# LoRA output as one float32r matmul of 81 stacked rows, with fewer angle operations, rope tables for two batches first, and masks in other places

## The edit

The LoRA output becomes one float32r matmul of 81 rows: three blocks of 17 rows (16 rows of h and a row of ones; 16 rows of B and the bias), which start at partitions 0, 32 and 64, hold high by high, high by low and low by high, and the rows between are zero. ScalarE and VectorE make these parts in `split_h` and `split_B`, into tiles that are free until the attention. The sine and cosine angles share one range reduction. The splits of x for batches 2 to 5 come ahead of the angles. The rope tables of batches 0 and 1 are made first, those of the others later, the last one (`cos_k`) inside the first step of attention. The masks of batches 0 to 3 are made two batches earlier in the prologue, and those of 4 to 7 at the end of the first step of attention. Angles, table weights and key positions now live in `wo_raw`, so that the first load of the output weights waits for all tables and all masks. The gather of the second cache page block is issued ahead of `rope_q1` and `rms_of`.

```diff
+            sp.dma_start(xT_b[B - 2], xT[B - 2]).then_inc(xT_in[B - 2], 16)
...
             sp.wait_ge(lin_done, B)
+            sp.wait_ge(table_step, TABLE_STEPS)
+            sp.wait_ge(masks_ready, B)
             sp.dma_start(wo_raw[:], wo[0]).then_inc(wo_in, 16)
...
             def lora_out(b):
-                if b == 0:
-                    pe.wait_ge(bias_in, 16 * NB)
-                    pe.wait_ge(ones_ready, 1)
-                pe.wait_ge(b_in[b % NB], 16 * (b // NB + 1))
-                pe.wait_ge(h_ready, b + 1)
-                pe.matmul(lin_bank[b], h_b[:, b % 4], b_b[b % NB], start=False, stop=True).then_inc(lin_done, 1)
+                pe.wait_ge(b_hi, 2 * (b + 1))
+                pe.wait_ge(b_lo, b + 1)
+                pe.wait_ge(h_hi, 2 * (b + 1))
+                pe.wait_ge(h_lo, b + 1)
+                pe.matmul(lin_bank[b], h_s[0:STACK, b % 4], b_s[b % 2][0:STACK], start=False, stop=True).then_inc(lin_done, 1)
...
-            def copy_h(b):
+            def split_h(b):
                 act.wait_ge(h_done, b + 1)
...
+                nc.scalar.mul(h_s[0:R, b % 4], h_bank[b][0:R, 0:P], LORA_SCALE).then_inc(h_hi, 1)
+                act.wait_ge(h_hi, 2 * b + 1)
+                nc.scalar.activation(h_s[PSIZE:PSIZE + R, b % 4], h_s[0:R, b % 4].bitcast(F32), ACT.Copy).then_inc(h_hi, 1)
+
+            def split_B(b):
...
+                nc.scalar.activation(b_s[b % 2][TOP], b_b[b % NB], ACT.Copy).then_inc(b_hi, 1)
+                nc.scalar.activation(b_s[b % 2][BOTTOM], b_b[b % NB], ACT.Copy).then_inc(b_hi, 1)
...
+            split_xT(2)
+            split_xT(3)
...
-            for b in range(B):
-                then(v.tensor_scalar(theta[:, b], invf_t, pos[:, b:b + 1], None, ALU.mult))
-            for b in range(2, EARLY):
-                split_xT(b)
-            for dst, quarter in ((sin_t, 0.0), (cos_t, 0.25)):
-                then(v.tensor_scalar(turns, theta, 1 / TWO_PI, quarter, ALU.mult, ALU.add))
-                then(v.tensor_scalar(turns, turns, ROUND, None, ALU.add))
-                then(v.tensor_scalar(turns, turns, -ROUND, None, ALU.add))
-                then(v.scalar_tensor_tensor(out=dst, in0=turns, scalar=-float(C1), in1=theta, op0=ALU.mult, op1=ALU.add))
-                then(v.scalar_tensor_tensor(out=dst, in0=turns, scalar=-float(C2), in1=dst, op0=ALU.mult, op1=ALU.add))
-                then(v.scalar_tensor_tensor(out=dst, in0=turns, scalar=-float(C3), in1=dst, op0=ALU.mult, op1=ALU.add))
-                then(v.tensor_scalar(dst, dst, quarter * TWO_PI, None, ALU.add))
-                then(v.tensor_scalar(dst, dst, PI_IN, -PI_IN, ALU.min, ALU.max))
+            then(v.tensor_tensor(theta, invf_t[:, None, :].to_broadcast([P, B, HALF]), pos[:, :, None].to_broadcast([P, B, HALF]), ALU.mult))
+            then(v.tensor_scalar(turns, theta, 1 / TWO_PI, None, ALU.mult))
+            then(v.tensor_scalar(turns, turns, ROUND, None, ALU.add))
+            then(v.tensor_scalar(turns, turns, -ROUND, None, ALU.add))
+            then(v.scalar_tensor_tensor(out=theta, in0=turns, scalar=-float(C1), in1=theta, op0=ALU.mult, op1=ALU.add))
+            then(v.scalar_tensor_tensor(out=theta, in0=turns, scalar=-float(C2), in1=theta, op0=ALU.mult, op1=ALU.add))
+            then(v.scalar_tensor_tensor(out=theta, in0=turns, scalar=-float(C3), in1=theta, op0=ALU.mult, op1=ALU.add))
+            then(v.tensor_scalar(turns, theta, float(np.pi / 2), -TWO_PI, ALU.is_gt, ALU.mult))
+            then(v.scalar_tensor_tensor(out=cos_t, in0=turns, scalar=float(np.pi / 2), in1=theta, op0=ALU.add, op1=ALU.add))
+            v.tensor_scalar(sin_t, theta, PI_IN, -PI_IN, ALU.min, ALU.max).then_inc(angle_step, 1)
+            v.tensor_scalar(cos_t, cos_t, PI_IN, -PI_IN, ALU.min, ALU.max).then_inc(angle_step, 1)
...
+            def split_h(b):
+                dve.wait_ge(h_hi, 2 * b + 1)
+                v.scalar_tensor_tensor(out=h_s[2 * PSIZE:2 * PSIZE + R, b % 4], in0=h_bank[b][0:R, 0:P], scalar=float(LORA_SCALE),
+                                       in1=h_s[0:R, b % 4].bitcast(F32), op0=ALU.mult, op1=ALU.subtract).then_inc(h_lo, 1)
+
+            def split_B(b):
+                dve.wait_ge(b_hi, 2 * b + 1)
+                low(b_s[b % 2][MIDDLE], b_b[b % NB], b_s[b % 2][TOP]).then_inc(b_lo, 1)
...
             def maximum(s, b, h):
...
+                if h == 0 and s in (0, B // 2):
+                    dve.wait_ge(masks_ready, s + B // 2)
...
+            split_xT(EARLY)
+            split_B(0)
+            split_h(0)
             for b in range(B - 1):
-                if EARLY <= b + 2 < B:
-                    split_xT(b + 2)
+                split_h(b + 1)
+                if b == 2:
+                    split_xT(EARLY + 1)
+                if b == B - 2:
+                    split_xT(B - 1)
                 if b:
                     split_x1(b - 1)
                 add_linear(b)
-                if b == 2:
+                split_B(b + 1)
+                if b == EARLY - 1:
+                    split_xT(B - 2)
                     split_wqkv(0)
+                if b == EARLY:
+                    masks(range(0, B // 2))
                 if b == B - 3:
                     cache_lo(0, 0)
-                    masks(range(0, B // 2))
                     rope_q2(0, 0)
...
             split_x1(B - 2)
-            masks(range(B // 2, B))
...
                         split_k(s + 1, bn)
+                    if first and b == 0:
+                        masks(range(B // 2, B))
                     if b == 0:
                         split_wo(g, (0, 1))
...
             split_wqkv(0)
+            gather_B(3)
             pool.wait_ge(sincos_ready, 2)
-            gather_B(3)
+            sin_table(sin_q, 0, 0, FIRST)
+            sin_table(sin_k, 1, 0, FIRST)
             gather_B(4)
+            cos_table(cos_q, 0, 0, FIRST)
+            cos_table(cos_k, 1, 0, FIRST)
+            split_v(0, 0)
+            gather_B(5)
             pool.wait_ge(wqkv_lo_dve, HALF_K)
-            rope_tables((cos_q, sin_q), qw_t, minus_w_t[:, 0], EARLY + 2)
-            gather_B(5)
-            rope_tables((cos_k, sin_k), kw_t, minus_w_t[:, 1], EARLY + 3)
-            split_v(0, 0)
+            sin_table(sin_q, 0, FIRST, B)
             gather_B(6)
+            sin_table(sin_k, 1, FIRST, B)
+            pool.wait_ge(lin_done, EARLY + 2)
+            gather(1)
+            gather_B(7)
             rope_q1(0, 0)
             pool.wait_ge(angles_ready, 1)
             rms_of(0, 0)
-            pool.wait_ge(lin_done, EARLY + 2)
-            gather(1)
-            gather_B(7)
+            cos_table(cos_q, 0, FIRST, B)
...
                     if project_next:
                         rms_of(s + 1, bn)
+                    if first and b == 0:
+                        cos_table(cos_k, 1, FIRST, B)
```

More of the change, by code:

```diff
@@ L60 @@
 PI_IN = 3.1415925
+STACK = 2 * PSIZE + R + 1
+FIRST = 2
 def cond_resid_kernel(nc, x, xT, WT, bias, lora_A, lora_B, wqkv, wo, kv, ident, rope_rows, keys, ints, out):
@@ L145, in cond_resid_kernel @@
         b_idx = sb("b_idx", [P, B], I32)
-        h_b = sb("h_b", [R + 1, 4, P])
+        h_s = sb("h_s", [P, 4, P], F32R)
         ones = sb("ones", [P, P])
@@ L150, in cond_resid_kernel @@
         NB = len(b_b)
+        b_s = [oT_hi, oT_lo]
+        TOP, MIDDLE, BOTTOM = slice(0, R + 1), slice(PSIZE, PSIZE + R + 1), slice(2 * PSIZE, 2 * PSIZE + R + 1)
         lw, lw_hi, lw_lo = wo_raw, wo_hi, wo_lo
@@ L155, in cond_resid_kernel @@
         flat = prob[:, :, :].rearrange("p h n -> p (h n)")
-        theta, turns, sin_t, cos_t = (flat[:, i * B * HALF:(i + 1) * B * HALF].rearrange("p (b n) -> p b n", b=B)
-                                      for i in range(4))
+        theta, turns = (flat[:, i * B * HALF:(i + 1) * B * HALF].rearrange("p (b n) -> p b n", b=B) for i in range(2))
+        sin_t, cos_t = (wo_raw[:, i].rearrange("p (b n) -> p b n", b=B) for i in (2, 3))
         a_b = flat[:, REP * HID:].rearrange("p (b t r) -> p b t r", b=B, t=KT)
@@ L163, in cond_resid_kernel @@
         places += [kv_raw[:, 1, 2 * i:2 * i + 2].rearrange("p t n -> p (t n)") for i in range(2)]
-        places += [flat[:, 0:HID], wqkv_raw[:, 0, 0:HID]]
+        places += [flat[:, 2 * HID:3 * HID], wqkv_raw[:, 0, 0:HID]]
         xT_b = [place.rearrange("p (t n) -> p t n", t=KT) for place in places]
         rows_t = qk[:, 0:HALF + 2 * D]
-        invf_t, qw_t, kw_t = rows_t[:, 0:HALF], rows_t[:, HALF:HALF + D], rows_t[:, HALF + D:HALF + 2 * D]
-        minus_w_t = qk[:, HALF + 2 * D:2 * HALF + 2 * D + HALF].rearrange("p (w n) -> p w n", n=HALF)
-        key_t = flat[:, B * HALF:B * HALF + L]
+        invf_t = rows_t[:, 0:HALF]
+        w_t = wo_raw[:, 1, 0:2 * D].rearrange("p (w n) -> p w n", w=2)
+        minus_w_t = wo_raw[:, 1, 2 * D:3 * D].rearrange("p (w n) -> p w n", w=2)
+        key_t = flat[:, 3 * HID:3 * HID + L]
         key_pos = wo_raw[:, 0]
@@ L181, in cond_resid_kernel @@
         bias_in = sem("bias_in")
```

(119 more changed lines are left out.)

5 lines of the change are left out of this document (1 added, 4 removed).

## The program it belongs to

```python
# layer 0, x: (8, 128, 512)
base_out = einsum('bti,oi->bto', x, W) + b
A = lora_As[adapter_mapping]; Bm = lora_Bs[adapter_mapping]      # rank R = 16
x = x + base_out + einsum('btr,bro->bto', einsum('bti,bir->btr', x, A), Bm) * 2.0
# layer 1: 32 query heads and 8 key heads of 128
q, k, v = x @ Wq.T, x @ Wk.T, x @ Wv.T
q = rope(rmsnorm(q, q_norm_w), pos); k = rope(rmsnorm(k, k_norm_w), pos)   # pos = cache_seqlens + token
scores = where(valid, einsum(q, concat(k_cache[block_table], k)) / sqrt(128), -1e30)
x = x + einsum(softmax(scores), concat(v_cache[block_table], v)) @ Wo.T
```

## The kernel as it stood

| | |
|---|---|
| time, median of 3 runs | 1166.21 us (1165.56 to 1173.15) |
| profiled execution | 1165.87 us, span 1164.0 us |
| TensorE matmul busy | 1151.6 us (99%) |
| VectorE busy | 926.0 us (80%) |
| ScalarE busy | 758.3 us (65%) |
| GpSimd busy | 700.0 us (60%) |
| chain that ended last | PE 95%, DVE 2%, DMA 1% |

### Profiler output for the unedited kernel

The page is one execution under the profiler, slowest core; times in us unless marked ns, Lnnn a source line. Parts: engine busy times, 40 slices in busy tenths (PEclk is TensorE's granted clock), DMA queues, the critical chain, the costliest instruction groups (busy, mean ns, idle before and its releaser), DMA issues.

```text
span 1164.0 us, 19770 instructions
## 1 busy us (share of the span) xinstructions
PE 1151.6 (99%) x6892; PEld 1016.9 (87%) x6892; DVE 926.0 (80%) x2309; ACT 758.3 (65%) x2017; POOL 700.0 (60%) x765
## 2 busy tenths in 40 slices
PE   8999999999999999999999999999999999999997
PEld 6688888888888888888888888888888888888886
DVE  7787778887888778878788778887788877887775
ACT  4366676666677567766667657666676665775663
POOL 6765567555765557556576556655675655755551
PEclk9999999999999999999999999999999999999999
DMA  7141102201022102120121110221021111011100
GB/s 238 63 170 37 37 19 91 73 19 37 25 85 73 38 22 88 39 72 19 37 91 55 37 37 19 91 73 36 20 78 51 55 37 37 19 37 55 43 22 28
DMA packets 16696, 64.17 MB, mean 55 GB/s; under 512 B 2131, under 2 KB 2387, under 8 KB 14550
## 3 DMA queue, kind: packets, MB, share of 16 engines
q0 software_dynamic: 9728, 34.08, 9.7%
q1 hardware_dynamic: 6726, 28.58, 6.6%
q10 hardware_dynamic: 144, 0.26, 0.1%
HBM read 60.82 MB, written 2.10 MB: 54 GB/s over the span
## 4 chain that ended last, share of the span: by engine, by line
PE 95%; DVE 2%; DMA 1%; ACT 0%; issue 0%; POOL 0%; POOLq 0%; SPq 0%; DVEq 0%; ACTq 0%
PE ps_r L274 13%; PE ps_r L276 13%; PE ps_r L275 13%; PE ps_s L420 12%; PE ps_s L274 7%; PE ps_s L276 6%; PE ps_s L275 6%; PE ps_o L274 6%; PE ps_o L276 6%; PE ps_o L275 6%; PE ps_r L382 2%; PE ps_r L389 2%; PE ps_r L394 1%; DMA kv_raw<-kv,idx 0%; DMA small_i<-ints 0%
## 5 line engine op out<-in xcount | busy, mean ns | idle before, releaser
L936 POOL TENSOR_SCALAR prob<-prob,inv_sum 128x640 f32<-128x640 f32 x256 | 247.7, 974 | 232.4 <-DVE inv_sum L827 232.4
L816 DVE CUSTOM_DVE_ANT_0 prob<-ps_s,mask 128x640 f32<-128x640 f32 x256 | 209.5, 818 | 169.3 <-PE ps_s L276 169.3
L579 ACT ACTIVATE prob<-prob,neg_max,rs 128x640 f32<-128x640 f32 x256 | 236.4, 923 | 102.9 <-DVE neg_max L822 92.3
L588 ACT ACTIVATE pT_hi<-ps_s 128x512 fp32r<-128x512 f32 x256 | 139.3, 599 | 127.3 <-PE ps_s L420 127.3
L274 PE MATMUL ps_r<-wqkv_hi,x1T_hi 128*128 128x512 f32 (+1 forms) x512 | 178.2, 348 | 0.0
L276 PE MATMUL ps_r<-wqkv_hi,x1T_lo 128*128 128x512 f32 (+1 forms) x512 | 172.9, 338 | 0.0
L275 PE MATMUL ps_r<-wqkv_lo,x1T_hi 128*128 128x512 f32 (+1 forms) x512 | 172.0, 336 | 0.0
L680 DVE TENSOR_TENSOR pT_lo<-ps_s,pT_hi 128x512 fp32r<-128x512 f32 x256 | 164.1, 682 | 7.1 <-ACT pT_hi L588 2.1
L420 PEld LDWEIGHTS ps_s<-eye,prob 128*128 128x128 f32 x1280 | 147.5, 140 | 20.1 <-POOL prob L936 1.5
L420 PE MATMUL ps_s<-eye,prob 128*128 128x128 f32 x1280 | 160.9, 272 | 1.1 <-POOL prob L936 1.1
L274 PE MATMUL ps_s<-kT_hi,qT_hi 128*128 128x320 f32 x512 | 158.1, 309 | 0.9 <-DVE row_max L816 0.6
(11 more groups left out here) (169 smaller groups left out, 2717.6 us busy)
## 6 DMA issues: line engine op xcount, KB each, us to landing
wqkv_raw<-wqkv SPq DMA_DIRECT2D x8, 1536.0 KB, 7.5
wo_raw<-wo SPq DMA_DIRECT2D x8, 1024.0 KB, 4.9
out<-acc SPq DMA_DIRECT2D x8, 256.0 KB, 2.0
wo_raw<-WT SPq DMA_DIRECT2D x4, 256.0 KB, 4.4
acc<-x SPq DMA_DIRECT2D x1, 1024.0 KB, 5.6
kv_raw<-kv,idx POOLq DMA_INDIRECT x64, 4.4
acc<-x SPq DMA_DIRECT2D x4, 256.0 KB, 3.5
acc<-xT SPq DMA_DIRECT2D x3, 256.0 KB, 5.0
```

Source lines behind the costliest of these rows:

```text
L579: nc.scalar.activation(prob[:, h], prob[:, h], ACT.Exp, scale=rs[:, b % 2, h:h + 1], bias=neg_max[:, h:h + 1], accum_out=row_sum[:, h:h + ...
L588: nc.scalar.activation(pT_tiles[t][0], ps_s[:, t % 4], ACT.Copy).then_inc(p_hi, 1)
L816: v.tensor_tensor_reduce(out=prob[:, h].rearrange("p (a n) -> p a n", a=2), in0=ps_s[:, 2 * (h % 2):2 * (h % 2) + 2, 0:NH], in1=mask[:, b] ...
L936: q.tensor_scalar(prob[:, h], prob[:, h], inv_sum[:, h:h + 1], 1.0, ALU.mult, ALU.mult).then_inc(prob_ready, 1)
```

## Measured

New time over old: 1.0051, so slower.

The changed kernel takes 1173.5 us (median of 18 runs, 1171.23 to 1175.63) beside 1167.18 us for the kernel before (18 runs): ratio 1.0051, interval 1.0037 to 1.0064, which is about 6 us slower. Executions differ by a few us, and the mean granted clock of TensorE goes with it: beside the experiments the kernel before took 1165.2 to 1166.0 us where its mean clock was 1.0 and 1170.7 to 1173.1 us where it was 0.994 or 0.995. The profiled execution of the changed kernel took 1174.79 us with a span of 1173.0 us, one of the longer ones; that of the kernel before was one of the shorter.

The account below looks back on a forecast made before the run. The prediction took TensorE as the bound, with only the first 80 us or so able to move. A gain of 5.5 us less a loss of 5 us gave 0.5 us less: 1165.5 us, between 1158.5 and 1170.0 us.

Parts of the forecast that it names:

- the loss: Second step of attention: the first maximum comes 7 us late and TensorE stands for 4 to 6.5 us, say 5.
- the gain: Prologue: the last LoRA output ends 4 to 8 us earlier, 5.5 in the middle; the attention starts 3 to 5 us earlier.
- the late load of the output weights: Second step: the load waits for the last masks, ending at 77.8 us, takes 4.9 us and lands at 82.7 us.
- TensorE's 0.8 us a batch: Prologue: each of eight LoRA outputs takes 0.23 us of TensorE instead of 1.05 us, 6.6 us in all.
- the new splits on ScalarE and VectorE: Prologue: splits of h and B cost about 2 us a batch on ScalarE, turning part of the 6.6 us into waits.
- the 6.6 us: Prologue: TensorE time saved over all eight LoRA outputs by the shorter matmul.
- The angles: Prologue: they end at 24.9 us and hold back the first residual add; one range reduction ends them some 4 us earlier.
- The first masks: Prologue: 3.6 us in front of the first rope leave that place, but only move two batches ahead on a fuller VectorE.
- The strongest way to the other side: Output weights early enough, or VectorE gets past them; TensorE saving and earlier angles stay: 11 to 12 us, 1154 us.

## Afterwards

### Why the prediction was wrong: the loss came near its size, the gain was never there

The prediction was 1165.5 us, between 1158.5 and 1170.0 us: a prologue 5.5 us shorter, against a stall of 5 us in the second step of attention. Measured were 1173.5 us, 0.51% over the kernel before: 5.9 us by the ratio, 6.3 us by the medians. (A gain of 5.5 us less 5 us from 1166.2 us is 1165.7 us; the small slip changes nothing.)

**The main cause of the longer time is the late load of the output weights, and that step of the prediction was right in its path and near in its size.** The changed kernel keeps angles, table weights and key positions in the buffer into which the first output weights are loaded, and so the load waits for the last masks, which the change makes at the end of the first step of attention. VectorE's queue then holds the split of these weights in front of the second step's first maximum, which the softmax of the scores waits for. The prediction put the load's end 4.9 us behind the masks and the maximum 7 us later than before, with TensorE standing for 5 us. In the trace the load ran from 80.52 to 85.4 us, the maximum came 7.5 us after the step's first scores in place of 1.2 us, and the second step took 23.2 us in place of 17.2. With only the masks of batches 4 to 7 and the last rope table moved back ahead of the first step, the load was issued 8.6 us sooner, the second step took 17.2 us and the kernel 1167.46 us: 5.2 of the 5.9 us by the ratios. That the 5 us came so near is in part luck: TensorE stood only 3.3 us for the first maximum, and 2.6 of the step's 6.0 us were lost behind it, where TensorE took 14.8 us to the third step in place of 12.2.

**The step that failed is the gain, a prologue that was to be shorter: "the end of the last LoRA output 4 to 8 us earlier, 5.5 us in the middle".** In the trace of the changed kernel the last LoRA output starts at 72.87 us, where it started at 68.75 us before; it ends 3.3 us later, the second step starts 3.3 us later, and the first scores of the attention 2.9 us later in place of 3 to 5 us earlier. The prediction took TensorE's 0.8 us a batch as time won, and named the new splits on ScalarE and VectorE only as a deduction. The queues of these engines had to be added up as the next bound:

- *The matmul did get as short as predicted.* The next matmul starts 0.24 us behind the last LoRA output of 81 rows (72.87 and 73.11 us); before, it took 1.05 us. But a shorter TensorE step in a prologue that other engines feed only makes TensorE wait: it was busy 37.45 us between 20 and 60 us before, and 30.72 us after.
- *VectorE became the bound.* It was busy 20.39 of the 21 us from 38 to 59 us, and from 37 to 59 us the chain of work that ended last lies on it, with a split of B of 0.7 to 1.1 us and a part of h of 0.3 us for each batch in its queue, in front of the residual adds, the rope and the split of q that TensorE waits for. With the early load and B split for two batches only (the LoRA terms of the others left out), the kernel was 2.3 us faster than with the early load and all splits, and the first scores came 1.9 us earlier. With the float32 LoRA output put back the changed kernel took 1169.27 us, faster than with the short matmul, and with the early load as well 1166.53 us against 1167.46 us. So the stacking, as it stands, was worth nothing to the time, and by the ratios it cost 2.1 to 3.9 us (0.9 to 4.2 us by the medians). These differences lie within their intervals or at the edge; that it did not bring the 6.6 us is clear. No run had the stacked output, the early load and a full clock together, so what the stacking would be worth then is open.
- *The angles ended earlier than predicted, and a transfer took their place.* They end at 19.2 us in place of 24.9, but the first residual add starts at 22.59 in place of 24.97 us, held by the transfer of x, which is issued at 17.1 us, behind a gather of A, and lands 5.4 us later. The prediction followed the angles to the add and didn't ask what the add waits for next.
- *The first masks stayed on the path.* The prediction, and the description of the change, have them two batches ahead; in the code they stand behind the residual add of the fifth batch in place of the sixth, one batch ahead, in a queue that had become fuller, as the prediction feared. They start at 47.38 us, where they started at 47.77 us before. The permutation of the key positions in front of them, 0.83 us before, took 3.25 us.

**The clock, which the prediction left out, explains little of the changed kernel's time by the runs, and much of what the rest of the change lost.** After the waits in the prologue the granted clock is 0.50, the lower of its two levels (1.2 GHz), for some 6 us at 28 and again at 60 us; from 28 to 34 us these matmuls lie on the chain that ended last. Yet filling TensorE's waits with matmuls that nothing reads kept the mean clock at 0.998 to 1.0 and left 1172.22 us, 0.7 us less (1.3 us by the medians). In the second step TensorE took 14.8 us from the first maximum to the third step with the clock kept up, and 14.8 us without: other engines set the pace. For the prologue the same is an inference, as the added matmuls can themselves hold TensorE there. With the float32 LoRA output put back and the weights loaded early it is otherwise: TensorE is busy 9.1 and 10 us of each 10 us from 20 to 40 us, a wait of 0.9 us for the first residual add is followed by some 10 us at 0.50, and six added matmuls in that wait brought the kernel from 1166.53 to 1163.01 us (2.4 us by the ratios, the kernel before being 0.5 us faster beside the second). That is 0.33% under the kernel before (interval 0.18 to 0.48%). So angles, order of the splits, tables, masks and gather were together worth 3.8 us by the ratio once the clock stayed up, and 3.0 us by the medians; the ratio counts in that the kernel before lost clock in three of its executions and took 1172 to 1173 us. The prediction's idea that part of the change helps was right, but for a smaller part than it counted, and no run divides that part further. The Trainium skill (TensorE: Matmul & The Clock Gate, What's actually happening) says that a gate passes all or half of the clock's pulses by how busy the array has recently been. The rows agree with the two levels, 1.00 and 0.50.

**The strongest way to the other side** in the prediction was 1154 us, 11 to 12 us less, by a load that comes early enough and the whole gain of TensorE and angles. With the load early the kernel took 1167.46 us, so this was the same over-sized gain. Its own terms, 6.6 us of TensorE and some 4 us of angles, also add up to 10.6 us and not to 11 or 12.

The account of the 5.9 us by the ratios: the rest of the change, as it stands, 1.4 us less; the stacked LoRA output 2.1 us more; the late load 5.2 us more. Only the last is clear of the noise. What stays open is why the kernel with the early load and few splits of B still has its first scores at 56.55 us, no earlier than the kernel before: TensorE waits 3.8 us for residual adds there, 1.1 us for a part of h, and 2.6 us for a cause that the profile does not show, and its granted clock is 0.92, 0.91 and 0.83 in the stretches from 20, 30 and 50 us.

### What to carry to other kernels

Before time taken from a busy engine is counted as won, add up the queues of the engines that feed it over the same stretch, with the work that the change puts there. When a scratch value moves into a buffer that is later loaded, find the load, its new release and the first instruction behind it in each in-order queue; here a load of 4.9 us that was issued 8.6 us later cost 5.2 us on an engine that did not yet need its data. A short wait of TensorE in a stretch that it bounds is to be read together with the granted clock of the next 10 us.

### What the runs showed that was not expected

One of the four copies of the key positions took 2.68 us, the others about 0.26 us (changed kernel, all instructions of the line, minimum, median and maximum in ns):

```profile
L765 DVE COPY wo_raw<-prob x4: 253/268/2677, 44.1 to 47.1; 128x128 f32<-128x128 f32 x4
```

In the kernel before all four took 0.26 to 0.28 us. GpSimd's timeline of the changed kernel has two rope-table products back to back at that time:

```profile
44.84 1.03 POOL L1008 TENSOR_TENSOR sin_k<-wo_raw 128x384 f32<-128x384 f32 x1
45.82 1.02 POOL L1009 TENSOR_TENSOR sin_k<-wo_raw 128x384 f32<-128x384 f32 x1
```

The long copy starts at 44.3 us, lies over both and ends 0.1 to 0.2 us behind the second, and with the early load, where these products start 2 us earlier, a copy of 2.67 us stands there too. Where the waits of TensorE were filled, the products ended at 44.23 us and the copies began at 44.82 us, and all four together took 0.83 us. No run was made to move the products alone, so the link is by time only. The Trainium skill (SBUF — State Buffer, SBUF: two separate sides) says that VectorE and GpSimd share a pair of ports as an exclusive lock, which an operation of GpSimd, or one of VectorE in a mode of two ports, holds for the whole instruction. The rows agree in that the copy ends only once the products are over; it stayed through two of them, 2.4 us longer than the others.
